# Four sequences' keys of a windowed attention made before the expert tiles, and each attention step's matrix work in two runs

## The diff under test

Four things change together. The keys of the first two pairs of sequences (four halves) are made in the last four steps of stage b, ahead of the expert tiles, with ScalarE adding their bias; the first tile waits for them. In stage d all matmuls with 128 columns of weights stand together in a step, and all small ones behind them; the blocks of 64 columns are computed as blocks of 32 (twice as many matmuls). Softmax, the turn of the weights and the output move one step later, with a third buffer of values; norm, its turn and the router's logits move too. The bias of the later keys is split between VectorE and ScalarE, the bias of the output goes from VectorE to GpSimd, and VectorE's order in a step becomes scores, residual, combine, keys, norm of the next input, weights, norm.

```diff
+RING_V = 3
...
+        vw = area(0, 1024 * RING_V).rearrange("p (z c) -> p z c", z=RING_V)
...
+        EARLY_PAIRS = 2
+        EARLY_KEYS = {NB + 2 + i: divmod(i, 2) for i in range(2 * EARLY_PAIRS)}
-        TURN_C, TAIL_D, LOGITS_D = 2, 3, 4
+        TURN_C, TURN_D, NORM_D, TAIL_D, LOGITS_D = 2, 2, 3, 4, 5
...
+            def early_keys(step):
+                if step in EARLY_KEYS:
+                    p, half = EARLY_KEYS[step]
+                    act.wait_ge(d_kps, 2 * p + half + 1)
+                    for i in range(4):
+                        h = 4 * half + i
+                        k = nc.scalar.activation(keys[:, p, h].rearrange("p b s -> p (b s)"),
+                                                 psum[:, 2 * half + i // 2, 2 * P * (i % 2):2 * P * (i % 2 + 1)],
+                                                 ACT.Identity, bias=uvec[:, h:h + 1])
+                    k.then_inc(d_keys_act, 1)
...
+            act.wait_ge(l1_dve, 2)
+                                    (7, lambda b, z: b_halves(b + 7)), (7, lambda b, z: early_keys(b + 7))], peel=NB)
...
-                nc.scalar.copy(vw[:, z], psum[:, 4:6, :].rearrange("p a c -> p (a c)")).then_inc(d_vw, 1)
+                if b >= RING_V:
+                    act.wait_ge(d_y, b - RING_V + 1)
+                nc.scalar.copy(vw[:, (b + 1) % RING_V], psum[:, 4:6, :].rearrange("p a c -> p (a c)")).then_inc(d_vw, 1)
...
-            software_pipeline(act, [(0, d_vw_copy), (1, d_aT_copy), (TAIL_D, tail_evict("d")), (0, d_ctail), (0, d_softmax),
-                                    (7, lambda b, z: e_early(b + 7))], peel=NB)
+            def d_keys(p, half):
+                act.wait_ge(d_kps, 2 * p + half + 1)
+                act.wait_ge(d_s, 2 * p - 2)
+                for h in range(4 * half + 2, 4 * half + 4):
+                    k = nc.scalar.activation(keys[:, p % 2, h].rearrange("p b s -> p (b s)"), psum[:, 1, 2 * P * (h % 2):2 * P * (h % 2 + 1)],
+                                             ACT.Identity, bias=uvec[:, h:h + 1])
+                k.then_inc(d_keys_act, 1)
+
+            def d_next_keys(b, z):
+                if EARLY_PAIRS <= b // 2 + 1 < NB // 2:
+                    d_keys(b // 2 + 1, b % 2)
+
+            software_pipeline(act, [(1, d_vw_copy), (2, d_aT_copy), (TAIL_D, tail_evict("d")), (0, d_ctail), (1, d_softmax),
+                                    (0, d_next_keys), (7, lambda b, z: e_early(b + 7))], peel=NB)
...
+            def d_add_bias(b, z):
+                if b == 0:
+                    pool.wait_ge(l1_dve, L1_DONE)
+                pool.wait_ge(tails["c"]["xn"], b + 1)
+                nc.gpsimd.tensor_tensor(x[:, b, :], x[:, b, :], bias_rows[:, 0, :], ALU.add).then_inc(d_xb, 1)
...
-            software_pipeline(pool, [(0, lambda b, z: c_gather(b, 1)), (0, lambda b, z: c_tail(b, 1)),
-                                     (1, tail_rstd("d")), (TAIL_D, tail_keep("d")), (0, e_biases),
+            software_pipeline(pool, [(0, lambda b, z: c_gather(b, 1)), (NORM_D, tail_rstd("d")), (TAIL_D, tail_keep("d")),
+                                     (0, lambda b, z: c_tail(b, 1)), (0, d_add_bias), (0, e_biases),
...
-                of = slice(4 * half, 4 * half + 4)
+                dve.wait_ge(d_s, 2 * p - 2)
+                of = slice(4 * half, 4 * half + 2)
                 nc.vector.tensor_tensor(keys[:, p % 2, of].rearrange("p h b s -> p h (b s)"),
-                                        psum[:, 0:2, :].rearrange("p a (h c) -> p (a h) c", h=2),
-                                        uvec[:, of].unsqueeze(2).to_broadcast([P, 4, 2 * P]), ALU.add).then_inc(d_keys_set, 1)
+                                        psum[:, 0, :].rearrange("p (h c) -> p h c", h=2),
+                                        uvec[:, of].unsqueeze(2).to_broadcast([P, 2, 2 * P]), ALU.add).then_inc(d_keys_dve, 1)
...
-            for half in range(2):
-                d_keys(0, half)
-            software_pipeline(dve, [(1, d_weights), (0, lambda b, z: e_route(b)), (0, d_scores), (2, tail_norm("d")),
-                                    (0, lambda b, z: c_tail(lambda late: d_step(b, late), 1)), (0, d_next_keys),
-                                    (0, add_bias(1, d_xb)), (1, d_residual), (1, tail_stats("d", d_x)), (1, tail_aggr("d")),
-                                    (7, lambda b, z: e_early(b + 7))], peel=NB)
+            software_pipeline(dve, [(0, lambda b, z: e_route(b)), (1, d_scores), (NORM_D, d_residual), (NORM_D, tail_stats("d", d_x)),
+                                    (NORM_D, tail_aggr("d")), (0, d_combine), (0, d_next_keys),
+                                    (0, d_cnorm), (1, d_weights), (NORM_D, tail_norm("d")), (7, lambda b, z: e_early(b + 7))], peel=NB)
...
+            def keys_of(p, half, bank):
+                for i in range(4):
+                    m = nc.tensor.matmul(psum[:, bank + i // 2, 2 * P * (i % 2):2 * P * (i % 2 + 1)], qk1[:, 4 * half + i, :],
+                                         ctxS[:, 2 * p:2 * p + 2, :].rearrange("p b s -> p (b s)"), start=True, stop=True)
+                m.then_inc(d_kps, 1)
+
+            def early_keys(step):
+                if step in EARLY_KEYS:
+                    p, half = EARLY_KEYS[step]
+                    pe.wait_ge(ld_late, 16 * (N_LATE + 1))
+                    if p:
+                        pe.wait_ge(d_keys_act, 2 * (p - 1) + half + 1)
+                    keys_of(p, half, 2 * half)
...
+                                   (3, b_project), (2, b_output), (7, lambda b, z: attention_biases(b + 7)), (7, lambda b, z: early_keys(b + 7))], peel=NB)
...
+                if n == 0:
+                    pe.wait_ge(d_keys_act, 2 * EARLY_PAIRS)
...
-                if 2 * p + half:
-                    pe.wait_ge(d_keys_set, 2 * p + half)
-                for i in range(4):
-                    m = nc.tensor.matmul(psum[:, i // 2, 2 * P * (i % 2):2 * P * (i % 2 + 1)], qk1[:, 4 * half + i, :],
-                                         ctxS[:, 2 * p:2 * p + 2, :].rearrange("p b s -> p (b s)"), start=True, stop=True)
-                m.then_inc(d_kps, 1)
+                if 2 * p + half > 2 * EARLY_PAIRS:
+                    pe.wait_ge(d_keys_dve, 2 * (p - EARLY_PAIRS) + half)
+                    pe.wait_ge(d_keys_act, 2 * p + half)
+                keys_of(p, half, 0)
 
             def d_next_keys(b, z):
-                if b // 2 + 1 < NB // 2:
+                if EARLY_PAIRS <= b // 2 + 1 < NB // 2:
                     d_keys(b // 2 + 1, b % 2)
 
-            def d_values(b):
+            def d_values_whole(b, z):
                 if b:
                     pe.wait_ge(d_vw, b)
                 nc.tensor.matmul(psum[:, 4, 0:2 * D], ctxS[:, b, :], vo1[:, 0:2, :].rearrange("p h d -> p (h d)"), start=True, stop=True)
+
+            def d_values_tiles(b, z):
                 for e in range(2):
-                    for i in range(2):
-                        nc.tensor.matmul(psum[half_rows(i), 4, (2 + e) * D:(3 + e) * D], ctxS[:, b, half_rows(e)], vo1[:, 2 + i, :],
+                    for i in range(4):
+                        slots = class_rows(2 * e + i % 2)
+                        nc.tensor.matmul(psum[class_rows(i), 4, (2 + e) * D:(3 + e) * D], ctxS[:, b, slots], vo1[:, 2 + i // 2, :],
                                          start=True, stop=True)
                 for c in range(CLASSES):
                     for i in range(4):
@@ -1861,23 +1919,21 @@
                                              start=True, stop=True)
                 m.then_inc(d_vwp, 1)
 
-            def d_next_values(b, z):
-                if b + 1 < NB:
-                    d_values(b + 1)
-
-            def d_scores(b, z):
+            def d_scores_whole(b, z):
                 pe.wait_ge(tails["c"]["ev"], b + 1)
-                pe.wait_ge(d_keys_set, 2 * (b // 2) + 2)
+                if b // 2 >= EARLY_PAIRS:
+                    pe.wait_ge(d_keys_dve, 2 * (b // 2 - EARLY_PAIRS) + 2)
+                pe.wait_ge(d_keys_act, 2 * (b // 2) + 2)
                 if b >= 2:
                     pe.wait_ge(d_aT, b - 1)
+                nc.tensor.matmul(psum[:, 2 + z, 0:2 * P], xT[:, b, :], keys[:, b // 2 % 2, 0:2, z], start=True, stop=True)
+
+            def d_scores_tiles(b, z):
                 of = keys[:, b // 2 % 2, :, z]
-                nc.tensor.matmul(psum[:, 2 + z, 0:2 * P], xT[:, b, :], of[:, 0:2], start=True, stop=True)
-                for e in range(2):
-                    nc.tensor.matmul(psum[half_rows(e), 2 + z, 2 * P:3 * P], xT[:, b, half_rows(e)], of[:, 2:4, half_rows(e)],
-                                     start=True, stop=True)
-                for c in range(CLASSES):
-                    m = nc.tensor.matmul(psum[class_rows(c), 2 + z, 3 * P:4 * P], xT[:, b, class_rows(c)], of[:, 4:8, class_rows(c)],
-                                         start=True, stop=True)
```

(99 more changed lines are left out.)

## The computation

```python
# second attention: 8 heads of width 128, window of 64 keys, dilation 1, 1, 2, 2, 4, 4, 8, 8
q = jnp.einsum('bld,hed->bhle', query, Wq) + bq[:, None, :]
k = jnp.einsum('bld,hed->bhle', key, Wk) + bk[:, None, :]
v = jnp.einsum('bld,hed->bhle', value, Wv) + bv[:, None, :]
...
scores = jnp.einsum('bhld,bhlkd->bhlk', q, k_win)
scores = jnp.where(valid[None], scores, jnp.asarray(-1000000000.0, scores.dtype))
attn = jax.nn.softmax(scores, axis=-1)
out = jnp.einsum('bhlk,bhlkd->bhld', attn, v_win)
...
x = x + _L0_xattn_ref(_layernorm(x, axis=-1), ctx_1024, ctx_1024, ...)
x = x + _L0_ffn_ref(_layernorm(x, axis=-1), ...)
x = x + _L1_xattn_ref(_layernorm(x, axis=-1), ctx_1024, ctx_1024, ...)
x = x + _L1_ffn_ref(_layernorm(x, axis=-1), ...)
```

## Baseline

| | |
|---|---|
| median of 3 runs | 463.58 us (461.35 to 464.56) |
| profiled execution, its time and span | 463.66 us, 461.9 us |
| busy over the span | PE 393.2, PEld 288.7, DVE 315.7, ACT 284.2, POOL 190.5 us |
| stage d, from the first keys to the last scores | 291.3 to 409.9 us |

### Its profile

How to read it: one execution, slowest core, us unless ns; L and a number is a source line. 1 busy time by engine, 2 the same in 40 slices (tenths; PEclk the granted TensorE clock), 3 DMA queues, 4 the chain that set the end, 5 groups by cost and what they waited for, 6 DMA issues and landing times.

```text
span 461.9 us, 12230 instructions
## 1 busy us (share of the span) xinstructions
PE 393.2 (85%) x3946; PEld 288.7 (63%) x3946; DVE 315.7 (68%) x1118; ACT 284.2 (62%) x920; POOL 190.5 (41%) x342
## 2 busy tenths in 40 slices
PE   1887878749799979956999989799999999968985
PEld 0433333227667756645999979577677777646875
DVE  3699999984468895853643666278787877754842
ACT  1599999994656644512787778366575666654330
POOL 1644554450024432881674672314555342232200
PEclk9978888877899997965999999999999999995999
DMA  5898998000100000111443432100000000000011
GB/s 115 139 297 260 278 288 212 5 0 2 36 6 5 6 3 5 36 41 46 125 136 96 124 105 74 36 7 25 13 24 16 13 1 2 2 2 0 7 40 47
DMA packets 60512, 30.88 MB, mean 67 GB/s; under 512 B 16034, under 2 KB 58020, under 8 KB 60452
## 3 DMA queue, kind: packets, MB, share of 16 engines
q1 hardware_dynamic: 55668, 24.85, 20.5%
q0 software_dynamic: 2048, 4.20, 3.1%
q10 hardware_dynamic: 2736, 1.07, 1.0%
HBM read 14.37 MB, written 15.73 MB: 65 GB/s over the span
## 4 chain that ended last, share of the span: by engine, by line
PE 37%; DVE 4%; issue 4%; DMA 4%; POOL 2%; ACT 2%; SPq 1%; POOLq 0%; DVEq 0%; ACTq 0%
PE psum L1809 7%; PE psum L1842 6%; PE psum L1592 4%; PE psum L1820 3%; PE psum L1860 3%; PE psum L1874 2%; PE psum L1853 2%; PE psum L1856 2%; PE psum L1898 2%; DMA c_area<-by_expert,rows_at 1%; SPq L578 1%; ACT work L827 1%; PE psum L1900 1%; PE psum L1916 1%; PE psum L1903 1%
## 5 line engine op out<-in xcount | busy, mean ns | idle before, releaser
L714 ACT ACTIVATE wa<-psum,negmax 128x120 f32<-128x120 f32 x256 | 68.2, 434 | 1.0 <-DVE negmax L1111 1.0
L1627 PE MATMUL psum<-wa 64*128 64x480 f32 x128 | 44.4, 779 | 9.6 <-issue 6.5
L1809 PE MATMUL psum<-c_area,work 128*128 128x128 f32 x368 | 50.8, 282 | 0.0
L827 ACT ACTIVATE work<-work,d 128x32 f32<-128x32 f32 (+2 forms) x128 | 42.7, 334 | 6.3 <-DVE d L1512 6.1
L746 ACT ACTIVATE work<-psum 120x1024 f32<-120x1024 f32 x32 | 31.0, 1021 | 24.9 <-PE psum L1750 24.9
L1809 PEld LDWEIGHTS psum<-c_area,work 128*128 128x128 f32 x368 | 46.2, 197 | 0.1
L1124 DVE BATCH_NORM_STATS2 scored<-wa 128x6 f32<-128x240 f32 x128 | 43.3, 400 | 3.8 <-issue 3.4
L909 POOL TENSOR_TENSOR wa<-kT,cst 128x960 f32<-128x960 f32 x16 | 28.6, 1789 | 37.7 <-ACT kT L695 37.7
L1029 POOL DMA_INDIRECT c_area<-by_expert,rows_at x32 | 31.3, 979 | 25.6 <-DMA by_expert<-c_area 18.0
L1458 DVE TENSOR_TENSOR c_area<-psum,c_area 128x256 f32<-128x256 f32 x46 | 19.5, 424 | 30.0 <-ACT c_area L802 25.6
L980 POOL DMA_INDIRECT by_expert<-scored,rows_at x32 | 31.8, 994 | 19.5 <-PE psum L1592 11.6
(11 more groups left out here) (263 smaller groups left out, 966.9 us busy)
## 6 DMA issues: line engine op xcount, KB each, us to landing
by_expert<-work SPq DMA_DIRECT2D x12, 768.0 KB, 6.6
c_area<-by_expert SPq DMA_DIRECT2D x46, 64.0 KB
by_expert<-c_area SPq DMA_DIRECT2D x46, 64.0 KB, 1.7
x<-in_x_dram ACTq DMA_DIRECT2D x16, 64.0 KB, 3.5
work<-in_L_ffn_w_down_dram SPq DMA_DIRECT2D x1, 1024.0 KB
wa<-mscratch SPq DMA_DIRECT2D x64, 2.0 KB
out_dram<-wa SPq DMA_DIRECT2D x32, 32.0 KB, 1.6
wa<-in_ctx_dram SPq DMA_DIRECT2D x16, 60.0 KB, 3.9
```

The costliest lines, as they stand in the source:

```text
L714: e = nc.scalar.activation(prob[:, z, head, :], psum[:, score_bank(b, half) + h // 4, (h % 4) * LK:(h % 4 + 1) * LK], ACT.Exp, bias=negmax ...
L827: e = nc.scalar.activation(of_head(e1, z, h), of_head(s1, z, h), ACT.Exp, bias=d8[:, z, 0, h:h + 1], accum_out=d8[:, z, 1, h:h + 1])
L1627: m = nc.tensor.matmul(psum[:, score_bank(b, half) + g, 0:4 * LK], qs[rows, z, :], kexp[rows, z, 4 * half:4 * half + 4].rearrange("p i k - ...
L1809: m = nc.tensor.matmul(psum[:, n % 2, j * P:(j + 1) * P], ct_w[:, n % 2, j * P:(j + 1) * P], ct_xT[:, n % 2, :], start=True, stop=True)
```

## On the chip

New time over old: 0.9606, so faster.

The changed kernel takes 445.98 us (median of 10 runs, 443.02 to 448.39), the one before 463.74 us in the same series (461.35 to 466.97): ratio 0.9606, 95% interval 0.957 to 0.9642. The profiled execution has a span of 446.1 us, against 461.9 us before.

What follows compares the result with a forecast made beforehand. The prediction took TensorE to bound stage d and summed 463.6 - 8 (head) + 1.5 (early keys) - 9 (steps) + 2 (drain) = 450 us, 8 times in 10 between 443 and 458.

Steps and rivals of the forecast that it cites:

- The stage is bound by TensorE: Stage d: TensorE busy for all of the middle stretch at full clock, one step taking 7.40 us.
- the changes of shape: Stage d steps: weight loads wait for issue, 0.33 us each at 64-column blocks, near 1.7 us in a step.
- Steps go to 6.7 us: Stage d steps: from 7.40 to 6.7 us; 12 steps with keys give 0.75 us each, 9 us.
- ScalarE's larger load: Stage d steps: ScalarE's 4.9 us per step grows by 0.8 us of keys.
- a loop from weights through scores and exponentials: Stage d: scores, exponentials and weights form a loop from step to step of about 6.2 us.
- twice as many small matmuls: Stage d steps: twice the small matmuls take back 0.2 us of the saving in issue waits.
- The head gives back 8 us: Head of stage d, first keys to first turned weights: 14.3 us falls to 7 us; about 8 us back with the fourth half.
- The wait for the keys' bias: Head of stage d: a wait for the bias of three halves of keys lies within its 14.3 us.
- The early keys cost 1 to 2 us where they go: Drain ahead of the first tile: four halves overfill the gaps, but tiles start on a warmer engine; cost 1 to 2 us.
- The longer drain loses 2 us: End of the kernel: one more step of lag puts the last logits later, 2 us lost.

## Looking back

### Why the prediction came out right, and which terms were off

The main cause of the gain is that TensorE changes the width of its weights less often. Putting the old matrix order back into the changed kernel took the time from 445.98 to 461.28 us, 15.3 of the 17.8 us (14.3 by the ratios to the kernel before). The step follows the number of such changes in it:

| kernel | changes of width in a step | steady step, us | over 6.34, per added change |
|---|---|---|---|
| changed (two runs) | 2 | 6.34 | |
| 64-column blocks kept, three runs | 3 | 6.49 | 0.15 |
| a pair of runs for output, scores and values each | 6 | 7.01 | 0.17 |
| old matrix order in the changed kernel | 9 | 7.46 | 0.16 |
| kernel before | 9 | 7.46 | 0.16 |

Nine changes are 128 to 64 to 32 and back to 128, three times. It is the changes and not the number of pieces into which the work is cut: the kernel with six changes has as many pieces (wide and small ones of output, scores and values) as the changed one and pays 0.67 us, the one with three changes has three pieces more and pays 0.15. The Trainium skill, in "TensorEngine Tiling (Array Packing)", section Tiling Modes, says that changing the tiling mode, and not merely the tile, drains TensorE. The trace agrees in that each change has its price, 0.15 to 0.17 us on the average of each kernel; the draining itself has no row in it.

The prediction gave 450 us (443 to 458); point by point:

- *The stage is bound by TensorE, and the changes of shape cost issue waits of 0.33 us at the 64-column blocks.* Right. That bound held even with both biases back on VectorE, which was then busy for 19.0 of 20 us.
- *Steps go to 6.7 us, 0.75 us less each, 9 us in all.* The mechanism was right, the size too small: a step went from 7.46 to 6.34 us, 1.12 less. The prediction had reckoned 6.4 us for TensorE and then put 0.3 on top, for ScalarE's larger load and for a loop from weights through scores and exponentials. Neither held TensorE up by more than a few tenths now and then: the step was 6.34 us. It also took 0.2 us off for twice as many small matmuls, and they cost nothing that shows. Between the first and the thirteenth turned weights the kernel gained 11.0 us: twelve times 1.12 is 13.4, of which the first step gave back 1.7 at a fallen clock (7.62 us, the next 5.95) and two waits for the weights 0.6. The loop did have room: with 0.8 us of bias operations back on VectorE in each step, the step stayed at 6.34 and the kernel took 444.8 us.
- *The head gives back 8 us.* It gave 5.0: from 14.3 to 9.3 us, where the prediction had put 7 for what is left. The first scores came 6.8 us sooner after the start of the stage (0.5 us in place of 7.3), but from them to the turn of their weights passed 8.8 us in place of 7.0. ScalarE's list has the copy of the values ahead of the exponentials, and in the shorter head the values come only after the scores: the copy (1.01 us, from 298.77) and the load of ScalarE's table of functions (1.28 us) now stand ahead of the first exponential, which starts at 301.09 although the maxima were ready at 299.00. In the kernel before both were done by 297.7, ahead of the scores. These 2.1 us are about what the head is longer than the 7 us; that an earlier load of the table would give them back was not run. TensorE waits 2.16 us for the weights there. The granted clock then fell to 0.50 from 306 to 309 us, and the next keys took 3.27 us instead of 1.89. (The wait for the keys' bias that the prediction saw in the head is not in its rows; in the trace of the kernel before it is 1.41 us.)
- *The early keys cost 1 to 2 us where they go.* They cost 4.6: the first tile was turned at 216.21 instead of 211.61 us, and waited 1.75 us for ScalarE to add the last keys' bias (1.57 us in four operations, ended at 216.07). The keys took 9.35 us of matrix work (3.54, 1.89, 1.95 and 1.97), where 7 to 8 at full clock had been reckoned. The engine was warmer up to the first tile, with a mean granted clock of 0.91 from 196 to 216 us against 0.64 from 196 to 212 before. But after the wait of 1.75 us the clock fell to 0.50 within the first tile and came back in the stretch from 220 to 221 us (217 to 218 before), and all 46 tiles together gave back 0.2 us. These two terms together were forecast as 6.5 us gained and measured as 0.6; a kernel with the early keys undone took 446.15 us, the same as the changed one. This is the step of the sum that failed.
- *The longer drain loses 2 us.* It gained 4.2 (of the 15.8 in the spans, what is left behind the thirteenth turned weights). Fewer changes of width are not the reason: with the old matrix order put back into the changed kernel, this stretch took 63.4 us, against 63.6 in the changed kernel and 67.8 before. TensorE now waits for the residual there, 2.70, 1.56 and 0.90 us, while VectorE does routing ahead of it. But it waits only 2.09 us for the last weights, not 3.60, and its clock is then at half for about 7 us, not 10 (from 401.4 to 408.3 us; before from 415.7 to 425.9). By an estimate, half of the difference, some 1.7 us, is that clock. How the later lags, VectorE's new order and the moved biases share the 4.2 us was not separated.

So the sum came out at 13.6 us for 17.8 because errors met: 5.9 us too much credit for the keys, against 2.0 too little for the steps and 6.2 for the drain (in the spans, 15.8). The main cause was seen; that the other errors cancelled to 2 us is luck.

The later softmax earns little by itself and is still needed. In two runs the scores stand at the end of a step, and in the kernel before with two runs but the old lags, TensorE waited about 4.7 us per step for the weights: 552.1 us. An order of two runs with the scores nearer to the start of the step was not run.

### What to carry to other kernels

Where TensorE works with blocks of several widths and is busy throughout, count the changes of width in a step before counting matmuls: order the work so that equal widths stand together, and cut a middle width down to the smaller one if the columns run side by side anyway. Such grouping moves producers to the end of a step, so give the consumers one more step of lag with the buffers for it, or the gain turns into a wait. Work moved into an idle stretch is only free if nothing at the end of that stretch waits for its last operation. And where work is taken away from the head of a stage, look at what other engines did meanwhile: a copy or a table load that stood in a wait may come to stand in the path.

### What the runs showed of the hardware

- A change of the weights' width cost 0.15 to 0.17 us on the average at full clock, in the three orders with more changes than the changed kernel has.
- Four blocks of 32 columns took no longer than two of 64: the small scores were 16 instructions in 0.46 us from start to start (341.45 to 341.91), against 4 and 8 instructions in 0.27 and 0.25 us with the 64-column blocks kept.
- A load of ScalarE's table of functions took 1.28 us ahead of the first exponentials. In the kernel before it lay in a wait, in the changed one in the path.
- Three operations of VectorE took 1.09 to 1.10 us where an add of GpSimd ran beside them, and 0.83 us where it did not: in the changed kernel from 323 to 349 us against its last steps, and in the kernel with the biases on VectorE.
- The clock fell at the head of stage d in some kernels and not in others with the same idle time: after 2.16 us of waiting the next keys took 3.27 us in the changed kernel (granted clock 0.91 in 300 to 320 us) and 1.89 us in the kernel with the bias on VectorE. The latter's whole span is 3.9 us shorter, part of which is this, so a few runs cannot tell whether that kernel is really faster. Why the clock fell in one and not in the other is not shown.
